# Twelve buffers for the first tiles of x, and four sets of statistics, in a transformer layer kernel on eight cores

## The diff under test

Twelve tiles of x get a buffer each: the four of before, and eight in `wut` and `wft`, whose bf16 storage is read as f32. The twelve loads are issued without a wait, each with a semaphore; tiles 12 to 15 use the first four buffers again, after the normalisation of tiles 0 to 3. `fam1` has four sets in place of two, so the statistics of tile tc wait for the normalisation of tile tc - 4 and not tc - 2. The later waits on `ld_x` count from 32 in place of 64.

```diff
-    def fam(pfx):
-        t = sb(pfx, [128, 2 * 18], F32)
+    def fam(pfx, n=2):
+        t = sb(pfx, [128, n * 18], F32)
...
-    fam1, famy, famx, famf = fam("fa"), fam("fy"), fam("fx"), fam("ff")
+    fam1, famy, famx, famf = fam("fa", 4), fam("fy"), fam("fx"), fam("ff")
...
+    hx = [xt[j][:] for j in range(4)]
+    hx += [t[:].bitcast(F32)[:, j * D:(j + 1) * D] for t in (wut, wft) for j in range(4)]
+    hx += hx[:4]
...
-    ld_x = [sem(f"ld_x{j}") for j in range(4)]
+    ld_h = [sem(f"ld_x{j}") for j in range(12)]
+    ld_x = ld_h[:4]
... sync_program
-        for tc in range(4):
-            e.dma_start(xt[tc][:], x_d[0, tc * 128:(tc + 1) * 128, :]).then_inc(ld_x[tc], 16)
+        for tc in range(12):
+            e.dma_start(hx[tc], x_d[0, tc * 128:(tc + 1) * 128, :]).then_inc(ld_h[tc], 16)
             if tc == 1:
                 e.dma_start(mku[:], mku_d).then_inc(ld_mask, 16)
                 e.dma_start(mkl[:], mkl_d).then_inc(ld_mask, 16)
-        for tc in range(NTC - 4):
-            e.wait_ge(ln1a, tc + 1)
-            e.dma_start(xt[tc % 4][:], x_d[0, (tc + 4) * 128:(tc + 5) * 128, :]
-                        ).then_inc(ld_x[tc % 4], 16)
+        for tc in range(12, NTC):
+            e.wait_ge(ln1a, tc - 11)
+            e.dma_start(hx[tc], x_d[0, tc * 128:(tc + 1) * 128, :]).then_inc(ld_h[tc - 12], 16)
... act_program, normalise
-            f = fam1[tc % 2]
-            e.activation(lnp[tc % 4][:], xt[tc % 4][:], AF.Identity, bias=f["nb"],
+            f = fam1[tc % 4]
+            e.activation(lnp[tc % 4][:], hx[tc], AF.Identity, bias=f["nb"],
                          scale=f["rstd"]).then_inc(ln1a, 1)
... dve_program, ln1_head
-            f = fam1[tc % 2]
-            e.wait_ge(ld_x[tc % 4], 16 * (tc // 4 + 1))
-            if tc >= 2:
-                e.wait_ge(ln1a, tc - 1)
-            stats(f, xt[tc % 4])
+            f = fam1[tc % 4]
+            e.wait_ge(ld_h[tc % 12], 16 * (tc // 12 + 1))
+            if tc >= 4:
+                e.wait_ge(ln1a, tc - 3)
+            stats(f, hx[tc])
... pool_program
-            f = fam1[tc % 2]
+            f = fam1[tc % 4]
             e.wait_ge(v_rdy, 2 * tc + 2)
-            if tc >= 2:
-                e.wait_ge(ln1a, tc - 1)
+            if tc >= 4:
+                e.wait_ge(ln1a, tc - 3)
```

More of the change, by code:

```diff
@@ L389, in fam @@
                      ve=t[:, 18 * j + 16:18 * j + 17], nm=t[:, 18 * j + 17:18 * j + 18])
-                for j in range(2)]
-    fam1, famy, famx, famf = fam("fa"), fam("fy"), fam("fx"), fam("ff")
+                for j in range(n)]
+    fam1, famy, famx, famf = fam("fa", 4), fam("fy"), fam("fx"), fam("ff")
     psS = [pst("psS0", 1024), pst("psS1", 1024)]
@@ L921, in dve_program @@
                     tc = it[1]
-                    e.wait_ge(ld_x[2], 64 + 16 * (tc + 1))
+                    e.wait_ge(ld_x[2], 32 + 16 * (tc + 1))
                     if tc == 0:
@@ L954, in dve_program @@
                     e.tensor_scalar(f["nb"], f["mean"], f["rstd"], -1.0, ALU.mult, ALU.mult)
-                    e.wait_ge(ld_x[n % 2], 64 + 16 * (n // 2 + 1))
+                    e.wait_ge(ld_x[n % 2], 32 + 16 * (n // 2 + 1))
                     own.tick(e.scalar_tensor_tensor(x[:], yt[:], f["rstd"], x[:],
```

## The program it belongs to

```python
def attn(x, Wk, Wq, Wv, Wu, bu):            # 16 heads of 64, scale = 1/8
    keys    = x @ jnp.triu(Wk).T
    queries = x @ jnp.tril(Wq).T
    values  = x @ Wv.T
    dot = jnp.einsum('bqhs,bkhs->bhqk', queries, keys) * scale
    att = jax.nn.softmax(dot, axis=-1)
    out = jnp.einsum('bhqk,bkhs->bqhs', att, values).reshape(b, t, e)
    return out @ Wu.T + bu

def ffn(x, weight, disha):
    pooled = x.reshape(*x.shape[:-1], 16, 64).sum(axis=-2)
    return jnp.einsum('bsd,od->bso', x, weight) + pooled @ disha

x = x + layernorm(attn(layernorm(x)))
x = x + layernorm(ffn(layernorm(x)))        # x: (16, 2048, 1024) f32
```

## Baseline

| | |
|---|---|
| time, median of 3 runs (lowest, highest) | 1384.92 us (1384.6, 1385.91) |
| the profiled execution: its own time | 1381.87 us |
| its span on the slowest core (all cores) | 1380.3 us (1373.5 to 1380.3) |
| granted TensorE clock of the cores | 0.973 to 0.978 |
| busy TensorE / ScalarE / VectorE / GpSimd | 89% / 75% / 55% / 9% |
| DMA, all of the span | 96.13 MB, 70 GB/s |

### One profiled run, no edit

The page is one execution under the profiler, slowest core; times in us unless marked ns, Lnnn a source line. Parts: engine busy times, 40 slices in busy tenths (PEclk is TensorE's granted clock), DMA queues, the critical chain, the costliest instruction groups (busy, mean ns, idle before and its releaser), DMA issues.

```text
span 1380.3 us, 42458 instructions; the slowest of 8 cores (1373.5 to 1380.3 us)
## 1 busy us (share of the span) xinstructions
PE 1233.7 (89%) x15680; PEld 663.2 (48%) x15680; DVE 762.0 (55%) x1547; ACT 1038.3 (75%) x1075; POOL 122.5 (9%) x237
## 2 busy tenths in 40 slices
PE   3899998999989999999999888889998999999974
PEld 2556664444444444444665555444444444444431
DVE  5533434577657765765355555346553665376655
ACT  5666669888888989986645555788988988988740
POOL 2211100010101000000000000000000100000000
PEclk9999999999999999999999998899999999999986
DMA  7635413332242315431312101131213121311110
GB/s 206 128 59 87 76 24 80 87 99 79 81 119 75 107 52 161 98 82 42 81 23 37 44 18 37 38 74 45 64 30 79 27 59 36 92 53 52 56 68 31
DMA packets 86644, 96.13 MB, mean 70 GB/s; under 512 B 53424, under 2 KB 67760, under 8 KB 86448
## 3 DMA queue, kind: packets, MB, share of 16 engines
q1 hardware_dynamic: 73776, 75.58, 18.1%
q0 software_dynamic: 12672, 17.83, 9.3%
HBM read 82.38 MB, written 28.84 MB: 81 GB/s over the span
## 4 chain that ended last, share of the span: by engine, by line
PE 65%; DVE 11%; ACT 9%; issue 8%; DMA 5%; POOL 1%; DVEq 1%; ACTq 0%; POOLq 0%; SPq 0%
PE psO L549 17%; PE psS L520 16%; ACT pt L739 8%; PE psF L633 8%; PE psF L601 8%; PE psF L642 7%; PE psF L589 4%; PE psF L578 4%; DMA yt<-x 1%; DMA o_b<-obt 1%; DVE lnx L817 1%; DMA aot<-o_b 1%; DMA out<-xt 1%; DVE ft L835 1%; DVE yt L829 1%
## 5 line engine op out<-in xcount | busy, mean ns | idle before, releaser
L739 ACT ACTIVATE pt<-psS 128x1024 bf16<-128x1024 f32 x1024 | 1000.3, 1032 | 274.5 <-PE psS L523 244.3
L520 PE MATMUL psS<-qf,kfm 64*128 64x256 bf16 x2048 | 384.3, 275 | 36.6 <-ACT pt L739 32.9
L549 PE MATMUL psO<-vp,pt 128*128 128x65 bf16 x8192 | 415.3, 196 | 1.2 <-DVE vp L794 0.6
L549 PEld LDWEIGHTS psO<-vp,pt 128*128 128x128 bf16 x8192 | 306.4, 98 | 192.6 <-issue 192.4
L523 PE MATMUL psS<-qf,kfm 64*128 64x256 bf16 x2048 | 386.9, 276 | 0.0
L520 PEld LDWEIGHTS psS<-qf,kfm 64*128 64x128 bf16 x2048 | 124.1, 94 | 308.5 <-issue 288.9
L633 PE MATMUL psF<-wut,aot 128*128 128x512 bf16 x480 | 140.5, 386 | 17.8 <-DMA aot<-o_b 11.5
L642 PE MATMUL psF<-wft,lnx 128*128 128x512 bf16 x480 | 138.7, 382 | 3.5 <-DVE lnx L817 3.3
L601 PE MATMUL psF<-wvb,lnxt 128*128 128x256 bf16 x1024 | 122.1, 273 | 0.0
L523 PEld LDWEIGHTS psS<-qf,kfm 64*128 64x128 bf16 x2048 | 120.6, 94 | 0.0
L601 PEld LDWEIGHTS psF<-wvb,lnxt 128*128 128x128 bf16 x1024 | 96.5, 98 | 13.0 <-issue 0.2
(11 more groups left out here) (83 smaller groups left out, 884.4 us busy)
## 6 DMA issues: line engine op xcount, KB each, us to landing
xt<-x SPq DMA_DIRECT2D x60, 512.0 KB, 4.0
out<-xt SPq DMA_DIRECT2D x32, 512.0 KB, 2.7
aot<-o_b SPq DMA_DIRECT2D x30, 256.0 KB, 3.4
o_b<-obt SPq DMA_DIRECT2D x56, 128.0 KB, 2.5
wvb<-wv POOLq DMA_DIRECT2D x8, 512.0 KB, 5.8
ln_b<-lnt SPq DMA_DIRECT2D x16, 256.0 KB, 2.1
lnxt<-ln_b SPq DMA_DIRECT2D x16, 256.0 KB, 4.8
yt<-x SPq DMA_DIRECT2D x4, 512.0 KB, 8.7
```

What stands on the lines that cost most here:

```text
L520: e.matmul(ps[:, i * 256:(i + 1) * 256], kfm[0:64, k0:k0 + 128], qf[0:64, q0:q0 + 256], start=(i == 0), stop=True, tile_position=(0, 0), s ...
L549: m = e.matmul(ps[:, c0:c0 + 65], p[:, h * 512 + i * 256 + qb * 128: h * 512 + i * 256 + (qb + 1) * 128], vp[:, v0:v0 + 65], start=(kc == ...
L739: e.activation(pt[s % 4][:, :], psS[s % 2][:, :], AF.Exp, scale=SCALE).then_inc(p_exp, 1)
```

## Measured

New time over old: 0.9979, so close to no change.

The changed kernel took 1382.64 us (median), the kernel before 1385.26 us beside it: a ratio of 0.9979, with a 95% interval of 0.9969 to 0.9989, so 1.5 to 4.3 us faster. The forecast was 1378 us, 7 us faster. The profiled execution has a span of 1376.6 us on the slowest core (1368.9 to 1376.6).

A forecast was written before the change was run, and what follows sets the result against it. The prediction took x's late loads to bound the first 67 us: last tile 8 us earlier, 13.1 us behind it, stage end near 59 us; less a little for weights, 7 us remain, giving 1378 us (1372.5 to 1383.5 us).

The forecast's parts named there:

- The loads of x held the stage, through their buffers: First 67 us: no engine holds the chain; x loads started late, each waiting for ScalarE to free one of four buffers.
- the sets would bring nothing of their own: Start stage: four sets of statistics let VectorE run further ahead of ScalarE; the same time, not more.
- The last tile lands 8 us earlier, near 46 us: Loads of x: DMA shares leave 10 us idle, some 2 us stay; last tile 8 us earlier, near 46 us.
- Behind that landing stand 13.1 us as before: End of the stage: last tile's path and last K and V groups take 13.1 us, so it ends near 59 us.
- ScalarE is the next limit, with a ceiling of 10 us: Start stage: 41.7 us of ScalarE work after its first 10 us, 5 us of last groups; end about 57 us.
- A little is lost to the weights: Start stage: weight loads share full DMA engines with x and hold K and V groups if late; 7 us remain.
- The gain is carried to the end: Behind the start: TensorE is nearly always busy, so the gain, 7 us, should be carried to the end.

## Looking back

### Why the predicted gain was too high

The forecast was a gain of 7 us, to 1378 us. Measured: 1382.64 us against 1385.26 us, a ratio of 0.9979 (0.9969 to 0.9989). The time lies within the range of 1372.5 to 1383.5 us; the size of the gain was missed. The stage in question is the first 67 us, in which the first batch's x is loaded, normalised and turned; the mark is the start of the exp of step 4, the first work behind it, as the mean of eight cores.

- **The loads of x held the stage, through their buffers: right.** With the twelve buffers alone, and the two sets of statistics of before, the mark moved from 67.8 to 63.7 us, as with the whole change (63.6 us), and the ratio was 0.9962 (0.9948 to 0.9976). The four sets alone gave 67.0 us and 1.0001. The forecast that the sets would bring nothing of their own held.
- **The last tile lands 8 us earlier, near 46 us: right in kind, too small.** It landed at 38.4 us in place of 53.1 us, 14.7 us earlier. The forecast filled the idle shares of the DMA engines. They did fill (share 1.0 from 10 to 40 us), but the rate at a full share was not the same either: 262 to 284 GB/s in the changed kernel, and 259 and 218 GB/s in the two full stretches of the kernel before. No run tells why. With 14.7 us in place of 8 us the same sum would have run into its ceiling of 10 us and missed by more.
- **Behind that landing stand 13.1 us as before: wrong, the step that failed.** The sum took the last load's 8 us over to the end of the stage, as if the last tile were still what everything waits for. It landed 14.7 us earlier, but its statistics began only 3.7 us earlier (49.6 us in place of 53.3 us, means of eight cores): it lay in its buffer for 11.2 us, before for 0.2 us. VectorE takes evictions and statistics in one order, and it had to evict TensorE's eighth group first. From these statistics to the first attention product it took 12.8 us (before 13.4 us), so the tail was sized rightly and hung on the wrong point. With 14 of the 16 loads of x left out altogether, the mark was at 63.2 us, 0.3 us from the changed kernel (1.9 us, if the longer stretches at a granted clock of 0.50 in that run are counted out). So after the change the loads of x cost little. Against the kernel before, leaving them out brought 4.6 us, 6.2 us at most with that clock counted out; the forecast took 8 us from a faster loading alone.
- **ScalarE is the next limit, with a ceiling of 10 us: not borne out.** Its 41.7 us of work were laid end to end from 10 us on, which gave an end of the stage at 57 us; it was 62.4 us, and 62.1 us without the loads. TensorE and the fixed order around it hold a part of this. From the start of the first V group on, 8 V groups of 1.75 us, 3 K groups of 1.73 us, 8 turnings (the products with the identity) of 0.6 to 0.9 us and the first scores are left, about 26 to 28 us of TensorE's work at its full rate (an estimate from these rows). The way to the first attention product took 31.2 us; TensorE was busy 27.7 us of them, and 1.4 us were lost to stretches with a granted clock of 0.50. With the K and V products of the stage halved and the loads as they are, the mark moved to 58.9 us, 4.6 us earlier: TensorE's work was worth at least that much, with ScalarE's work unchanged. ScalarE is not cleared by this. It was busy 9.5 us of the ten from 40 to 50 us in the changed kernel, and 9.6 us with the products halved. No run took work off it, and what it, the turns between the engines and TensorE's lower rate hold was not measured apart.
- **A little is lost to the weights: right in kind.** A first Q weight that took 8.0 us to land before took 11.4 us beside the full queue of x, and VectorE, with two masks ahead of tile 6's statistics, stood idle for 4.3 us (times of the slowest cores). With the two masks moved behind tile 7's statistics the mark came at 62.3 us, 1.3 us earlier. The Trainium skill, in "DMA: Bandwidth & Descriptors", section "Queues, rings and completion order", says that each DMA engine takes turns between the queues that have work for it; the trace agrees: this weight, issued at 11.55 us, had landed by 23.0 us, while tiles of x issued before 9.3 us took up to 22.2 us and so landed behind it.
- **The gain is carried to the end: right, as far as it can be seen.** The mark's 4.3 us are 4.4 us at step 256 and 3.5 us at step 1023. The measured 2.6 us between the medians has an interval of 1.5 to 4.3 us, and that of the buffers alone 3.3 to 7.2 us; 4.2 us lie in both. So the change in the medians is smaller than the gain at the mark, and whether a part of it was lost on the way is open. The slowest of eight cores is what counts, and their spans differ by 7.7 us in one execution, more than the whole gain.

The main cause of the measured time, then: x no longer waits for its buffers, which takes 4.3 us off the first stage. It is not more, although the last tile lands 14.7 us earlier, because that tile now waits 11.2 us for its turn in VectorE's order, behind the evictions of TensorE's groups: with the loads left out the mark comes only 0.3 us earlier still, and with TensorE's products halved 4.6 us. The 4.3 us are made up as follows, in means of eight cores: the first K group starts 2.5 us earlier (22.5 us), the way from there to the first V group is 1.1 us longer (8.7 us, the weights and the mask waits lie in it), and from there to the first attention product it is 2.9 us shorter (31.2 us).

### What to carry to other kernels

When a wait is taken off a chain, what it was worth is the distance to the next limit, and that limit has to be counted along the real order: every engine's work from the point where it can start, not the landing time moved forward with the old tail behind it. The control that settles it is cheap: leave the loads out and look whether the stage gets shorter. In the profile, the time between the landing of a tile and its first use tells the same: here it went from 0.2 to 11.2 us. Where an engine takes its work in one order, keep what needs a late input behind what doesn't, and expect only part of that back.

### What the runs showed of the hardware

TensorE worked at two rates in the first 35 us, and the granted clock in the rows shows only part of it. The eight matmuls of the first K group and of the second, in the changed kernel (TensorE's timeline):

```profile
22.61 3.62 PE L581 MATMUL psF<-lnxt,wkb 128*128 128x512 bf16 x8
...
36.44 1.89 PE L581 MATMUL psF<-lnxt,wkb 128*128 128x512 bf16 x8
```

In the first group one started every 427 ns (the middle interval of the group, as the mean of eight cores), in the second about every 216 ns, although the granted clock from 20 to 30 us is given as 0.98. The records of the clock begin only at 26.1 us in this core. TensorE had been busy 4.59 of the ten us before. The Trainium skill, in "TensorE: Matmul & The Clock Gate", section "Wait — 56ns, not 53.3ns?", gives 426.7 ns at 1.2 GHz and 215.7 ns at 2.4 GHz for this size; the trace agrees with both. So the first group ran at the lower of the two levels, and it took about 1.7 us longer (8 times the difference), in the kernel before as well.

All kernels showed stretches of 3.4 us or 6.8 us with a granted clock of 0.50 between 26 and 65 us, in most cores, at changing places; they cost the part after the first V group 1.3 to 3.0 us on average. Two kernels that reached the first V group 3 us earlier gave 0.3 and 1.6 us of it back in this way.
